# Fp32 keys for a second key group, two small loads on another queue, joined roots and a new order in a two-layer graph attention kernel

**Profiler page.** How to read it: one execution, slowest core, us unless ns; L and a number is a source line. 1 busy time by engine, 2 the same in 40 slices (tenths; PEclk the granted TensorE clock), 3 DMA queues, 4 the chain that set the end, 5 groups by cost and what they waited for, 6 DMA issues and landing times.

```text
span 117.6 us, 3222 instructions; the slowest of 8 cores (116.9 to 117.6 us)
## 1 busy us (share of the span) xinstructions
PE 102.9 (87%) x1018; PEld 85.1 (72%) x1018; DVE 103.0 (88%) x271; ACT 86.2 (73%) x212; POOL 58.1 (49%) x67
## 2 busy tenths in 40 slices
PE   0085999999999799999977978999999999999970
PEld 0054355849597699999977956899997958779970
DVE  0459999999799989879999868999999899999952
ACT  1544999999979999999999988969696544444000
POOL 5072684892191079999019492999980050000000
PEclk9999999999999999999999999999999999999998
DMA  3599999999999999999930774058995023000002
GB/s 56 97 249 309 289 241 264 248 284 204 331 346 342 235 305 293 257 223 143 113 42 0 109 89 30 0 45 56 79 66 36 3 6 45 0 0 6 0 0 89
DMA packets 13540, 16.26 MB, mean 138 GB/s; under 512 B 4947, under 2 KB 11476, under 8 KB 12500
## 3 DMA queue, kind: packets, MB, share of 16 engines
q1 hardware_dynamic: 6704, 12.78, 37.8%
q0 software_dynamic: 6528, 3.15, 28.4%
q10 hardware_dynamic: 292, 0.13, 0.4%
HBM read 18.94 MB, written 0.26 MB: 163 GB/s over the span
## 4 chain that ended last, share of the span: by engine, by line
PE 58%; DMA 14%; SPq 10%; issue 5%; DVE 5%; ACT 5%; DVEq 0%; ACTq 0%
DMA adj<-adjT 14%; PE O L494 9%; PE S L466 8%; PE O L499 8%; PE S L467 8%; PE S L468 8%; PE O L503 8%; PE O L501 8%; SPq L335 4%; SPq L341 2%; SPq L338 2%; DVE rows L739 2%; SPq L347 1%; PE T L425 1%; ACT wts L626 1%
## 5 line engine op out<-in xcount | busy, mean ns | idle before, releaser
L626 ACT ACTIVATE wts<-S,key_scale 128x256 f32<-128x256 f32 (+1 forms) x96 | 44.9, 569 | 12.4 <-PE S L468 7.7
L1059 POOL TENSOR_TENSOR roots<-moments,neg_half 128x4 f32<-128x4 f32 (+1 forms) x17 | 18.2, 1081 | 20.9 <-DVE squares_x L768 13.5
L867 DVE TENSOR_TENSOR wts<-adj,wts 128x1024 f32<-128x1024 f32 x22 | 26.5, 1221 | 2.3 <-ACT wts L633 1.4
L466 PE MATMUL S<-q_T,keys 128*128 128x256 f16 (+1 forms) x92 | 28.0, 305 | 0.5 <-ACT wts L626 0.5
L468 PE MATMUL S<-q_T,keys 128*128 128x256 f16 (+1 forms) x92 | 28.0, 305 | 0.0
L467 PE MATMUL S<-q_T,keys 128*128 128x256 f16 (+1 forms) x92 | 28.0, 305 | 0.0
L503 PE MATMUL O<-vals,wts_lo 128*128 128x129 f16 x160 | 27.9, 219 | 0.0
L499 PE MATMUL O<-vals,wts 128*128 128x129 f16 x160 | 27.9, 221 | 0.0
L501 PE MATMUL O<-vals,wts 128*128 128x128 f16 x160 | 27.8, 218 | 0.0
L1059 POOL TENSOR_TENSOR key_scale<-y_ss,neg_half 128x4 f32<-128x4 f32 x8 | 19.8, 2656 | 11.7 <-DVE y_ss L823 11.7
L873 DVE TENSOR_TENSOR wts_lo<-wts 128x1024 f16<-128x1024 f32 x20 | 23.9, 1220 | 0.3
(11 more groups left out here) (91 smaller groups left out, 131.3 us busy)
## 6 DMA issues: line engine op xcount, KB each, us to landing
adj<-adjT SPq DMA_DIRECT2D x8, 1024.0 KB, 16.4
y_rows<-y_keys SPq DMA_DIRECT2D x8, 256.0 KB, 9.1
keys<-yT POOLq DMA_DIRECT2D x16, 128.0 KB, 9.0
rows<-x_keys SPq DMA_DIRECT2D x7, 256.0 KB, 7.5
vals<-y_keys POOLq DMA_DIRECT2D x8, 128.0 KB, 8.5
out<-x_res SPq DMA_DIRECT2D x1, 192.0 KB, 2.0
x_res<-x_own SPq DMA_DIRECT2D x1, 128.0 KB, 3.6
x_res<-x_own SPq DMA_DIRECT2D x1, 64.0 KB, 2.1
```

What stands on the lines that cost most here:

```text
L466: nc.tensor.matmul(o, k[:, 0, :], q[:, 0, :], start=True, stop=False)
L626: last = nc.scalar.activation(e[:, c], S[i % 2][:, c], ACT.Exp if layer else ACT.Tanh, scale=key_scale[layer][:, t0 + j:t0 + j + 1])
L867: nc.vector.tensor_tensor(tiles(wts[i % SLOTS]), a, tiles(e), ALU.mult).then_inc(wts_ready, 1)
L1059: nc.gpsimd.tensor_tensor(out_, in_, neg_half[:, 0:in_.shape[1]], ALU.pow).then_inc(ready, 1)
```

**Old kernel.**

| | before |
|---|---|
| time, median of 3 runs | 119.96 us (119.55 to 120.42) |
| the profiled execution's own time | 119.16 us |
| its span on the slowest core | 117.6 us (116.9 to 117.6 on the eight) |
| PE busy | 102.9 us (87%) |
| DVE busy | 103.0 us (88%) |
| ACT busy | 86.2 us (73%) |
| POOL busy | 58.1 us (49%) |
| HBM read | 18.94 MB, 163 GB/s over the span |

**Reference program.**

```python
h = jnp.maximum(_layernorm(x), 0.0)                  # x: 4096 x 128, fp32
# layer 0
y = jnp.linalg.norm(h, axis=-1, keepdims=True)
A = h @ h.T / (y @ y.T) * b
A = jnp.tanh(A / 8.0) * 8.0
A = jnp.exp(A) * adj                                 # adj: 4096 x 4096, zeros and ones
A = A / jnp.sum(A, axis=-1, keepdims=True)
x = x + (A @ h) @ W.T + bias
# layer 1
h = jnp.maximum(_layernorm(x), 0.0)
cos = l2norm(h) @ l2norm(y1).T                       # y1: 4096 x 128
P = softmax(cos + (1.0 - adj) * -1e10, axis=-1)
x = x + 0.5 * (P @ y1) + 0.5 * h
```

**Patch.** Group 1's keys stay in fp32, as group 0's do, so its scores take one fp32 matmul per tile and its low part is no longer computed. The two tiny loads of `bias` and `b` go from ScalarE's queue to SyncE's, ahead of the first x group. For the centred groups 1 to 4, one GpSimd instruction of 128x8 takes both roots (of the variance and of the sum of squares), where two of 128x4 did. The order of all engines is new.

```diff
-FP32_KEYS = (0,)
+FP32_KEYS = (0, 1)
 TENSOR_AT (the layer 0 part)
-    scores=[5, 7, 8, 11, 12, 14, 15, 18, 19, 23, 28, 29, 31, 33, 34, 36, ...
-    turn_keys=[0, 4, 6, 9, 10, 21, 25, 26],  turn_q0=[2, 3],
+    scores=[6, 7, 8, 9, 12, 13, 17, 18, 21, 22, 26, 27, 31, 32, 34, 36, ...
+    turn_keys=[2, 4, 5, 10, 11, 16, 24, 28],  turn_q0=[0, 3],
     spread_rows=[1],
-    products=[13, 16, 17, 20, 22, ...
+    products=[14, 15, 19, 20, 23, ...
 SCALAR_AT
-    weights=[10, 13, 14, 17, ...   exps=[12, 18, 20, 21, ...
-    copy_keys=[2, 8, 11, 15, ...   copy_q0=[3, 5],  split_q0=[4, 6],
-    split_y=[28, 29, 31, 55, ...   square_y=[7, 9, 32, 57, ...
+    weights=[13, 15, 17, 18, ...   exps=[16, 20, 21, 26, ...
+    copy_keys=[6, 9, 12, 19, ...   copy_q0=[2, 7],  split_q0=[3, 8],
+    split_y=[5, 11, 14, 25, ...    square_y=[4, 10, 40, 60, ...
 VECTOR_AT
-    mask=[27, 40, 41, 42, ...      make_q0=[None, 7],  take_rows=[9],  low_q0=[11],
-    stats_x=[None, 5, 10, 15, 21, ...  centre_x=[None, 6, 14, 23, 24, ...
-    low_keys=[None, 18, 25, 39, 45, 57, None, None],
+    mask=[32, 38, 44, 45, ...      make_q0=[None, 8],  take_rows=[11], low_q0=[28],
+    stats_x=[None, 6, 7, 15, 17, ...   centre_x=[None, 9, 10, 21, 25, ...
+    low_keys=[None, None, 22, 37, 47, 58, None, None],
 POOL_AT
-    rstd_x=[4, 5, 6, 7, 12, 13, 14, 15],        inv_x=[None, 3, 8, 10, 16, 21, 23, 24],
+    rstd_x=[3, None, None, None, None, 7, 12, 17],  inv_x=[None, 2, 6, 10, 11, 18, 19, 20],
 DMA_AT (SyncE's queue)
-    load_x=[None, 0, 1, 4, 5, 7, 8, 10],    load_adj=[6, 12, 13, 15, ...
-    load_y=[2, 3, 11, 14, 18, 21, 22, 23],
+    load_rows=[0],
+    load_x=[None, 1, 2, 4, 7, 8, 12, 14],   load_adj=[9, 13, 15, 16, ...
+    load_y=[3, 5, 6, 11, 21, 22, 23, 24],
...
+            def load_rows():
+                sp.dma_start(row_in[:, D:D + 1], b.rearrange("(a d) -> a d", a=1)).then_inc(const_in, 16)
+                sp.dma_start(row_in[:, 0:D], bias.rearrange("(a d) -> a d", a=1)).then_inc(const_in, 16)
...
+        both = lambda g: g > 0 and centred(g)
+        rstd_done = lambda g: (x_inv, g) if both(g) else (x_rstd, count(lambda k: not both(k), g))
...
             def inv_x(g):
-                pool.wait_ge(x_ss[g], 1)
-                inverse_root(roots[:, g, 1, :], moments[:, g, 1, :], x_inv)
+                if both(g):
+                    pool.wait_ge(x_var, g + 1)
+                    pool.wait_ge(x_ss[g], 1)
+                    inverse_root(roots[:, g, :, :], moments[:, g, :, :], x_inv)
+                else:
+                    pool.wait_ge(x_ss[g], 1)
+                    inverse_root(roots[:, g, 1, :], moments[:, g, 1, :], x_inv)
```

More of the change, by code:

```diff
@@ L43 @@
 TENSOR_AT = dict(
-    scores=[5, 7, 8, 11, 12, 14, 15, 18, 19, 23, 28, 29, 31, 33, 34, 36, 48, 49, 50, 51, 54, 55, 57, 58, 60, 62,
-        63, 66, 67, 70, 72, 73],
-    turn_keys=[0, 4, 6, 9, 10, 21, 25, 26],
+    scores=[6, 7, 8, 9, 12, 13, 17, 18, 21, 22, 26, 27, 31, 32, 34, 36, 48, 49, 50, 51, 53, 55, 56, 58, 59, 61,
+        64, 65, 69, 70, 73, 75],
+    turn_keys=[2, 4, 5, 10, 11, 16, 24, 28],
     spread_rows=[1],
-    turn_q0=[2, 3],
+    turn_q0=[0, 3],
     turn_att=[40, 46],
@@ L51 @@
     turn_q1=[45, 52],
-    products=[13, 16, 17, 20, 22, 24, 27, 30, 32, 35, 37, 38, 39, 42, 43, 44, 53, 56, 59, 61, 64, 65, 68, 69,
-        71, 74, 75, 76, 77, 78, 79, 80],
+    products=[14, 15, 19, 20, 23, 25, 29, 30, 33, 35, 37, 38, 39, 42, 43, 44, 54, 57, 60, 62, 63, 66, 67, 68,
+        71, 72, 74, 76, 77, 78, 79, 80],
     keep_warm=[None, None, None, None],
@@ L57 @@
 SCALAR_AT = dict(
-    weights=[10, 13, 14, 17, 19, 23, 24, 27, 35, 36, 42, 43, 45, 48, 49, 52, 68, 69, 70, 72, 73, 74, 75, 77, 78,
-        79, 80, 81, 82, 83, 84, 85],
-    exps=[12, 18, 20, 21, 22, 25, 26, 37, 39, 40, 44, 46, 47, 50, 51, 53, None, None, None, None, None, None,
+    weights=[13, 15, 17, 18, 22, 24, 30, 31, 35, 36, 41, 43, 47, 48, 50, 54, 68, 69, 70, 72, 73, 74, 75, 76, 77,
+        78, 79, 81, 82, 83, 84, 85],
+    exps=[16, 20, 21, 26, 27, 28, 32, 34, 38, 44, 45, 46, 49, 52, 53, 55, None, None, None, None, None, None,
         None, None, None, None, None, None, None, None, None, None],
     rectify_x=[None, None, None, None, None, None, None, None],
-    split_x=[None, None, None, None, None, None, 30, 33],
+    split_x=[None, None, None, None, None, None, 33, 37],
     square_x=[None, None, None, None, None, None, None, None],
-    copy_keys=[2, 8, 11, 15, 16, 34, 38, 41],
+    copy_keys=[6, 9, 12, 19, 23, 29, 39, 42],
     square_own=[0, None],
     make_q0=[1, None],
-    copy_q0=[3, 5],
-    split_q0=[4, 6],
+    copy_q0=[2, 7],
+    split_q0=[3, 8],
     split_yT=[None, None, None, None, None, None, None, None],
     negate_yT=[None, None, None, None, None, None, None, None],
[L72 to L75, removed]
+    split_y=[5, 11, 14, 25, 51, 58, 59, 67],
+    negate_y=[None, None, None, None, None, None, None, None],
+    square_y=[4, 10, 40, 60, 61, 62, 66, 80],
+    copy_att=[56, 63],
+    copy_att_T=[57, 65],
     split_q1=[64, 71],
@@ L80 @@
 VECTOR_AT = dict(
[L81 to L84, removed]
+    mask=[32, 38, 44, 45, 49, 56, 64, 67, 68, 76, 77, 78, 79, 83, 84, 86, 115, 118, 120, 122, 124, 125, 126,
+        129, 130, 133, 139, 141, 142, 143, 148, 149],
@@ L85 @@
+    low=[None, None, None, None, None, None, None, None, None, None, None, 81, 82, None, 85, 88, 117, 121, 123,
+        127, 128, 131, 132, 135, 136, 137, 140, 144, 145, 146, 150, 151],
     stats_own=[0, 2],
-    stats_x=[None, 5, 10, 15, 21, 32, 33, 38],
-    var_x=[12, 13, 19, 20, 34, 36, 37, 44],
+    stats_x=[None, 6, 7, 15, 17, 30, 34, 43],
+    var_x=[5, 13, 14, 18, 19, 36, 42, 52],
     shift_x=[None, None, None, None, None, None, None, None],
     centre_own=[1, 3],
-    centre_x=[None, 6, 14, 23, 24, None, None, None],
@@ L91 @@
-    norm_x=[None, None, None, None, None, 49, 50, 51],
+    centre_x=[None, 9, 10, 21, 25, None, None, None],
+    norm_x=[None, None, None, None, None, 40, 50, 57],
     square_own=[None, 4],
-    square_x=[None, 8, 26, 28, 48, 60, 61, 62],
-    ones_x=[22, 29, 30, 31, 65, None, None, None],
-    low_keys=[None, 18, 25, 39, 45, 57, None, None],
[L96 to L100, removed]
+    square_x=[None, 16, 20, 31, 41, 48, 60, 62],
@@ L101 @@
+    ones_x=[23, 33, 39, 51, 66, None, None, None],
+    low_keys=[None, None, 22, 37, 47, 58, None, None],
+    low_x=[None, None, None, None, None, None, 55, 61],
+    scale_x=[12, 26, 35, 46, 53, 63, 65, 74],
+    take_rows=[11],
+    make_q0=[None, 8],
+    low_q0=[28],
     square_y=[None, None, None, None, None, None, None, None],
-    max_y=[46, 66, 85, 97, 103, 105, 111, 136],
+    max_y=[27, 29, 75, 96, 98, 102, 110, 138],
     low_yT=[None, None, None, None, None, None, None, None],
-    negate_yT=[58, 59, 70, 76, 77, 95, 96, 101],
+    negate_yT=[54, 70, 71, 72, 80, 97, 103, 105],
@@ L105 @@
     low_y=[None, None, None, None, None, None, None, None],
[L106 to L118, removed]
+    negate_y=[24, 59, 69, 73, 99, 100, 107, 134],
+    sum_1=[87, 104],
+    residual=[89, 106],
+    stats_1=[90, 108],
@@ L119 @@
+    var_1=[91, 109],
+    centre_1=[92, 111],
+    square_1=[93, 112],
+    max_1=[94, 114],
+    make_q1=[95, 116],
+    low_q1=[101, 119],
+    half_1=[113, 147],
+    base_1=[152, 153],
+    finish=[154, 155],
 )
 POOL_AT = dict(
-    rstd_x=[4, 5, 6, 7, 12, 13, 14, 15],
+    rstd_x=[3, None, None, None, None, 7, 12, 17],
     inv_own=[0, 1],
[L124 to L127, removed]
@@ L128 @@
-    inv_y=[30, 32, 33, 38, 39, 47, 50, 51],
+    inv_x=[None, 2, 6, 10, 11, 18, 19, 20],
+    cast_yT=[4, 5, 8, 9, 13, 14, 15, 23],
+    add_yT=[21, 26, 27, 29, 30, 41, 42, 47],
+    add_y=[25, 28, 31, 39, 43, 44, 45, 46],
+    inv_y=[16, 22, 24, 34, 35, 36, 38, 48],
     low=[None, None, None, None, None, None, None, None, None, None, None, None, None, None, None, None, None,
         None, None, None, None, None, None, None, None, None, None, None, None, None, None, None],
-    len_1=[36, 40],
@@ L132 @@
-    rstd_1=[41, 43],
+    len_1=[32, 37],
+    rstd_1=[33, 40],
 )
 DMA_AT = dict(
-    load_x=[None, 0, 1, 4, 5, 7, 8, 10],
-    load_adj=[6, 12, 13, 15, 16, 17, 19, 20],
-    load_w=[9],
-    load_y=[2, 3, 11, 14, 18, 21, 22, 23],
+    load_x=[None, 1, 2, 4, 7, 8, 12, 14],
+    load_adj=[9, 13, 15, 16, 17, 18, 19, 20],
+    load_rows=[0],
+    load_w=[10],
+    load_y=[3, 5, 6, 11, 21, 22, 23, 24],
     load_yT=[None, None, None, None, None, None, None, None],
-    store=[24, None],
+    store=[25, None],
@@ L256, in two_layers @@
         shift_col = sb("shift_col", [P, 1], F32)
-        neg_half = sb("neg_half", [P, 2 * GT], F32)
+        neg_half = sb("neg_half", [P, 2, GT], F32)
         ident = sb("ident", [P, P], F32)
@@ L268, in two_layers @@
         yT_added, yT_negated = by_group("yT_added", by_dma), by_group("yT_negated", by_dma)
-        y_added = by_group("y_added", rows_by_dma)
```

(28 more changed lines are left out.)

**After the run.** Slower: a run takes 1.7% more time than it did.

| | before | after |
|---|---|---|
| time, median of 4 runs each | 119.75 us (118.97 to 120.42) | 121.89 us (120.85 to 123.77) |
| ratio, 95% interval | | 1.0171 (1.012 to 1.0221) |
| the profiled execution's own time | 119.16 us | 123.77 us |
| spans of the eight cores | 116.9 to 117.6 us | 118.3 to 122.2 us |
| PE busy on the slowest core | 102.9 us | 105.0 us |

What follows compares the result with a forecast made beforehand. Layer 0's end was taken as set by the scores' start plus TensorE's work, layer 1 following. Terms +0.85 + 0.9 - 0.5 = +1.25 us, less 0.4 allowed, left about +0.9: 120.9 us, range 118.8 to 122.6.

Steps and rivals of the forecast that it cites:

- Where the first scores would start: Start of layer 0: first scores near 13.3 us in place of 11.5, behind query preparation and the turning of group 2.
- A turn moves ahead of the scores, -0.5 us: First scores: a turn of about 0.5 us moves ahead of them, taking 0.5 us off the sum.
- Half of the delay comes back, 0.9 us: First four fp32 records, at twice the later rate's time: time lost there is worth half, so the delay adds 0.9 us.
- The extra fp32 work, 0.85 us: TensorE's scores of group 1: four tiles in fp32 instead of three fp16 matmuls each cost about 0.85 us more.
- The small loads: Loads of b and bias take SyncE's issue slots before x group 1, an estimated 0.8 us, delaying the start.
- A shorter gap between the layers, -0.4 us: TensorE's 2.1 us idle between 60 and 70 us: new order and less VectorE work allow 0.4 us off.
- the way to the other side: In 15 to 60 us VectorE's list holds the pace; half-way point 1 us earlier, 118.4 us; faster by over 1%: 0.22.

Runs made afterwards that it cites:

- two further moves: Changed kernel with y group 0's work later, plus x group 2's turn behind two score steps (1.026), or y group 1's work behind their weights (1.0223).

**Why the prediction was right, and which of its steps failed.**

It said 120.9 us, 0.9 us slower, and the kernel is 1.7% slower at 121.89 us, some 2.0 us: right in direction and inside its range, at less than half the size. What cost most was not among its terms.

- **The main cause.** In the changed order ScalarE squares and copies y group 0 before it copies key group 0 and the second half of the query. The load of y group 0 lands between 9.1 and 12.7 us, ScalarE stands for it 0.8 to 4.2 us depending on the core, then works on it for 1.8 us (12.67 to 14.46 us on the latest core), and the key copy, the turn of group 2 and the first scores follow, 3.40 to 3.42 us after the first square on every core. This is about two thirds of the loss. With that y work alone put behind the key copies, the changed kernel's ratio fell from 1.0171 to 1.0064, the cores' first scores from 12.5 to 16.1 us to 11.4 to 12.6 us, and their spans came within 1.2 us of each other. What makes up the last 0.6% is open.
- **Where the first scores would start.** The prediction said 13.3 us, and the middle of the cores was 13.07 us (11.25 before). That the two are so near is luck, as the main reason was another. It named two small loads ahead of x group 1 and VectorE's query preparation behind the statistics of two groups. But VectorE's half of the query began no later than before (9.03 us in the middle of the cores, 9.26 before), and with the two loads back on ScalarE's queue the scores still began at 12.4 to 13.2 us. It also named the turn of x group 2 ahead of the scores, and that is a part. With the y work moved, the scores began 3.0 to 3.2 us behind VectorE's half of the query, where before it was 1.9 to 2.3 us, and 2.3 to 2.4 us with this turn put behind them as well. In the changed kernel, though, the turn itself waited for ScalarE. The load of y group 0 was not looked at, and it set single cores back, so the slowest: the cores of the three executions that were not profiled lie between 117.3 and 120.5 us, with the y work moved, in nine of ten executions, between 117.3 and 118.9 us.
- **A turn moves ahead of the scores, -0.5 us.** Mis-sized. In its old place between the first two steps the turn of group 2 took 0.60 us (from 14.72 us, core 7 of the kernel before), ahead of the scores 1.09 us. With the y work moved and this turn put back behind the first two steps, the scores began at 10.82 us in place of 11.95 in the middle of the cores, but ScalarE's next copy then waited for the turn and the kernel took 2.6% more than the one before. What the turn's place is worth in the changed kernel is not shown.
- **Half of the delay comes back, 0.9 us.** This step failed. It took the slow pace of the first fp32 scores as bound to a time, so that a later start would fall into it less. TensorE's weight loads for fp32 scores, each at the start of one record, in the kernel before (core 7) and after (core 0):

```profile
12.49 0.34 PEld L456 LDWEIGHTS S<-q_T,keys 128*128 128x128 f32 x1 [0.52 <-issue]
13.35 0.34 PEld L456 LDWEIGHTS S<-q_T,keys 128*128 128x128 f32 x1 [0.52 <-issue]
...
15.60 0.19 PEld L456 LDWEIGHTS S<-q_T,keys 128*128 128x128 f32 x1 [0.24 <-issue]
16.02 0.19 PEld L456 LDWEIGHTS S<-q_T,keys 128*128 128x128 f32 x1 [0.24 <-issue]
```

```profile
16.81 0.34 PEld L467 LDWEIGHTS S<-q_T,keys 128*128 128x128 f32 x1 [0.52 <-issue]
17.66 0.34 PEld L467 LDWEIGHTS S<-q_T,keys 128*128 128x128 f32 x1 [0.52 <-issue]
18.25 0.19 PEld L467 LDWEIGHTS S<-q_T,keys 128*128 128x128 f32 x1 [0.25 <-issue]
18.68 0.19 PEld L467 LDWEIGHTS S<-q_T,keys 128*128 128x128 f32 x1 [0.24 <-issue]
```

  The starts are 0.85 to 0.86 us apart at first and 0.42 to 0.43 us later. That is the ratio of TensorE's two clock levels, 1.2 and 2.4 GHz, but the column of the granted clock reads 1.00 in both stretches, so no row shows that the clock is the cause. In the kernel before, no core starts a slow load after 13.35 us; on core 5 of the changed kernel, whose scores began at 16.07 us, slow loads start up to 19.49 us. So the slow stretch moved with the scores, and nothing of the delay came back by it. The Trainium skill, "TensorE: Matmul & The Clock Gate", Part 1, says that activity releases the throttle; the shift of the slow stretch with TensorE's start would agree with it.

  More records even ran slowly: 4 to 7 on a core, before 3 or 4. From the first scores to the first projection the changed kernel took 50.2 us on the two cores with 4 of them and 51.3 us on the one with 7. With the y work moved it took 50.8 to 51.0 us whether none or five were slow, so there something else set the pace.
- **The extra fp32 work, 0.85 us.** Mis-sized as a term of the end: the fp32 keys alone in the kernel before cost 0.26 us (ratio 1.0022). The two records per tile are there, and TensorE's busy time rose from 102.9 to 103.7 us; what took up the rest is not shown.
- **The small loads.** For b and bias on SyncE's queue 0.8 us of its issue time was named, as a delay of the start. They do take it (0.83 us, from 1.96 to 2.79 us on core 5). Alone in the kernel before they cost 0.6 us, yet the first scores came no later (10.3 to 11.7 us). What grew was VectorE's wait for the adjacency at 26 and 31 us, from 1.3 to 2.9 us on the slowest core; that this is the way it costs is not shown by a run of its own. In the changed kernel, putting them back gave nothing that could be told from noise.
- **A shorter gap between the layers, -0.4 us.** It did not come: from the first projection to the last output row it took 52.4 us before and 52.7 us after in the middle of the cores. Nor did VectorE's shorter list bring the half-way point forward by 1 us, the way to the other side that was named: from the first scores to that projection it took 51.0 us before and 50.9 after.

**What to carry to other kernels.**

In an engine that works off its list in order, an item that waits for a transfer is put where the engine could stand anyway, and never ahead of a short copy that releases the start of TensorE. To read it, take the idle time with a DMA as its releaser on every core, not on one: the wait was 0.8 us on one core and 4.2 us on another, and the slowest core is the time. If an engine is nearly full, moving an item can exchange one wait for a longer one, as two further moves did here (2.6% and 2.2% slower than the kernel before, where the first move alone left 0.6%), and the lists of the engines that wait for it have to be reread.

**What the runs showed of the hardware that was not expected.**

- The load of one 256 KB y group, the seventh transfer of its queue, landed at 9.1 us on one core and 12.7 us on another in the same execution. With the two small loads back on ScalarE's queue, in another execution, it landed between 9.0 and 9.8 us on all eight.
- Joining two root instructions of GpSimd saves little: the four of 128x8 took 1.85 us each on average in the changed kernel (core 5), and two of 128x4 at the 1.13 us of the kernel before (core 7, mean of 15) make 2.26 us.
- Moving two transfers of 0.5 KB and 4 bytes from one queue to another changed the end by 0.5%, and the waits that grew lie more than 20 us later.
